# Sparse feed-forward: the first product, too, as seven block products of 256 columns

## What was changed

The first product of a task becomes seven products of 256 x 256 x 256, two matmuls of 256 columns each for every product, in four parts (2, 2, 2 and 1 products) placed between the other steps of the loop. GpSimd forms four sums of blocks of the layer's input once for each group (step Z), into the half of HT that held the context, and four sums of blocks of the weights once for each set. VectorE makes the other blocks with five additions of 256 columns; ScalarE copies the first product and takes the relu. The load of the paired context, which wants that half of HT, moves from step FC to the last task.

```diff
     def feed_forward_0(self, tasks, before_last):
-        def f1(task):
...
-            task.f1.pp = self.alternate("pp", 2)
+        def f1(task, part):
...
+            s.pp = []
+            for k in range(2 * part, min(2 * part + 2, 7)):
+                s.pp += self.use("pp", ("act",) if k in (0, 2) else ("dve",), 1)
+            task.pp += s.pp
...
             if following:
-                f1(following)
+                f1(following, 0)
             if done:
                 f4(done, 0)
             if following:
                 fz(following)
+                f1(following, 1)
...
             f2(task)
-            if not following:
+            if following:
+                f1(following, 2)
+            else:
                 before_last(0)
             if done:
                 f4(done, 2)
             f3(task)
+            if following:
+                f1(following, 3)
             if done:
                 f4(done, 3)
...
                 if st.kind == "FC":
                     sp.wait_ge(full["pp"], st.pp_before)
+                if st.kind == "F4" and st.task is ffn_tasks[-1] and st.part == 0:
+                    sp.wait_ge(full["pp"], st.task.pp[-1].n + 1)
                     load_paired(0)
                     load_paired(1)
...
+                if st.kind == "Z":
+                    b11, b12, b21, b22 = x_blocks(st.group)
+                    t = x_sums(st.group)
+                    pool.wait_ge(full["pp"], context_read)
+                    pool.wait_ge(by_act["tr"], plan.turned[GROUPS + st.group].tr[-1].act)
+                    pool.tensor_tensor(t[:, 0], b12, b11, ALU.subtract).then_inc(s_tsum, 1)
...
+                if st.kind == "F1" and st.part == 0 and (st.task.first or st.task.group == GROUPS - 1 and st.task.sub + 1 < FSETS):
...
+                    pool.wait_ge(s_w[wset % 2], loaded[wset])
+                    pool.tensor_tensor(t[:, 0], a21, a22, ALU.add).then_inc(s_w1sum, 1)
...
-                if st.kind == "F1" and st.task.first:
+                if st.kind == "F1" and st.part == 0 and st.task.first:
                     pool.wait_ge(s_held, 3 * GROUPS)
                     pool.memset(VB[:, :, :], 0.0).then_inc(s_vzero, 1)
...
+                    if st.part == 0:
+                        act.activation(relu_held[:, r, :], src[:, 0:256], ACT.Copy).then_inc(by_act["pp"], 1)
+                    else:
+                        act.activation(relu_flat[:, r, 0:256], src[:, 0:256], ACT.Relu).then_inc(by_act["pp"], 1)
+                if st.kind == "F1" and st.part == 3:
+                    act.wait_ge(by_dve["pp"], st.pp[0].dve)
+                    act.activation(relu_flat[:, st.task.n % 2, 256:1024], relu_flat[:, st.task.n % 2, 256:1024],
+                                   ACT.Relu).then_inc(s_relu, 1)
...
-                    dve.tensor_scalar(relu[:, task.n % 2, 1, :], bank("pp", task.f1.pp[1])[:, :], 0.0, None,
-                                      ALU.max).then_inc(by_dve["pp"], 1)
+                        dve.tensor_tensor(dst, other, bank("pp", u)[:, 0:256], ALU.add).then_inc(by_dve["pp"], 1)
...
+                    pairs = ((a11, b11), (s[:, 1], t[:, 1]), (a12, b21), (s[:, 2], t[:, 2]), (s[:, 0], t[:, 0]),
+                             (a22, t[:, 3]), (s[:, 3], b22))
+                    if st.part == 0:
+                        pe.wait_ge(s_w[task.wset % 2], loaded[task.wset])
+                    for k, u in enumerate(st.pp, 2 * st.part):
+                        a, b = pairs[k]
+                        ps = take("pp", u)
+                        if k == 1:
+                            pe.wait_ge(s_w1sum, 4 * task.sub + 2)
+                            pe.wait_ge(s_tsum, 4 * task.group + 2)
+                        if k == 3:
+                            pe.wait_ge(s_w1sum, 4 * task.sub + 4)
+                            pe.wait_ge(s_tsum, 4 * task.group + 4)
+                        fresh = k not in (2, 5, 6)
+                        for c in range(2):
+                            ins = pe.matmul(ps[:, 0:256], a[:, c, :], b[:, c, :], start=fresh and c == 0, stop=True,
+                                            skip_group_check=True)
+                        ins.then_inc(full["pp"], 1)
```

More of the change, by code:

```diff
@@ L407, in feed_forward_0 @@
     def feed_forward_0(self, tasks, before_last):
-        def f1(task):
[L409 to L415, removed]
-            task.f1.pp = self.alternate("pp", 2)
+        def f1(task, part):
+            if part == 0:
+                if task.sub == 0 and task.group >= 2:
+                    self.need(task)
+                    self.low_rank(task.group)
+                task.n = self.ffns
+                self.ffns += 1
+                task.f1 = self.add("F1", task=task, part=0)
+                task.f1.sc = self.use("sc", ("dve",), 2)
+                task.pp = []
+                s = task.f1
+            else:
+                s = self.add("F1", task=task, part=part)
+            s.pp = []
+            for k in range(2 * part, min(2 * part + 2, 7)):
+                s.pp += self.use("pp", ("act",) if k in (0, 2) else ("dve",), 1)
+            task.pp += s.pp
         def fz(task):
@@ L434, in f4 @@
             self.set_done[task.wset] = self.count("ou")
-        f1(tasks[0])
+        f1(tasks[0], 0)
         fz(tasks[0])
+        for part in range(1, 4):
+            f1(tasks[0], part)
         for i, task in enumerate(tasks):
@@ L603, in decoder_kernel @@
         cross_sum = AUX[:, 2048:4096].rearrange("p (g n) -> p g n", g=GROUPS)
+        relu_flat = OTf.rearrange("p (r n) -> p r n", r=2)
+        relu_held = SUMf[:, 2048:2560].rearrange("p (r n) -> p r n", r=2)
         blkmax = sums
@@ L651, in w2_sums, with w1_sums, x_sums, x_blocks @@
             return wslot(wset)[:, 2048:3072].rearrange("p (k n) -> p k n", k=4)
+        def w1_sums(wset):
+            return wslot(wset)[:, 3072:4096].rearrange("p (k c n) -> p k c n", k=4, c=2)
+        def x_sums(group):
+            return HT[:, :, group * GT:(group + 1) * GT].rearrange("p k (c n) -> p k c n", c=2)
+        def x_blocks(group):
+            at = TOK + group * GT
+            return [HT[:, 2 * r:2 * r + 2, at + h:at + h + 256] for r in range(2) for h in (0, 256)]
+        def w1_blocks(w1):
+            return [w1[:, 2 * r:2 * r + 2, c * P:(c + 1) * P] for c in range(2) for r in range(2)]
         def held_of(group):
@@ L724, in decoder_kernel @@
         s_wsum = sem("w2_sums_ready")
+        s_w1sum = sem("w1_sums_ready")
+        s_tsum = sem("x_block_sums_ready")
+        s_relu = sem("relu_done")
         s_xsum = sem("cross_sum_added")
@@ L757, in decoder_kernel @@
         stage3 = [t for t in cross_tasks if t.stage == 3]
-        ffn_tasks = [st.task for st in steps if st.kind == "F1"]
+        ffn_tasks = [st.task for st in steps if st.kind == "F1" and st.part == 0]
+        context_read = next(st for st in steps if st.kind == "FC").pp_before
         gate_tasks = [st.task for st in steps if st.kind == "G1" and st.part == 0]
@@ L1010, in _ @@
                     pool.tensor_tensor(SUM[:, 6], b21, SUM[:, 5], ALU.subtract).then_inc(s_osw, 1)
-                if st.kind == "F1" and st.task.first:
+                if st.kind == "Z":
[4 more added lines that the diff above has]
+                    pool.tensor_tensor(t[:, 0], b12, b11, ALU.subtract).then_inc(s_tsum, 1)
+                    pool.wait_ge(s_tsum, 4 * st.group + 1)
+                    pool.tensor_tensor(t[:, 1], b22, t[:, 0], ALU.subtract).then_inc(s_tsum, 1)
+                    pool.tensor_tensor(t[:, 2], b22, b12, ALU.subtract).then_inc(s_tsum, 1)
+                    pool.wait_ge(s_tsum, 4 * st.group + 2)
+                    pool.tensor_tensor(t[:, 3], b21, t[:, 1], ALU.subtract).then_inc(s_tsum, 1)
+                if st.kind == "F1" and st.part == 0 and (st.task.first or st.task.group == GROUPS - 1 and st.task.sub + 1 < FSETS):
+                    sub = st.task.sub + (not st.task.first)
+                    wset = st.task.wset + (not st.task.first)
+                    a11, a12, a21, a22 = w1_blocks(ffn_weights(wslot(wset))[0])
+                    t = w1_sums(wset)
+                    pool.wait_ge(s_w[wset % 2], loaded[wset])
+                    pool.tensor_tensor(t[:, 0], a21, a22, ALU.add).then_inc(s_w1sum, 1)
+                    pool.wait_ge(s_w1sum, 4 * sub + 1)
+                    pool.tensor_tensor(t[:, 1], t[:, 0], a11, ALU.subtract).then_inc(s_w1sum, 1)
+                    pool.tensor_tensor(t[:, 2], a11, a21, ALU.subtract).then_inc(s_w1sum, 1)
+                    pool.wait_ge(s_w1sum, 4 * sub + 2)
+                    pool.tensor_tensor(t[:, 3], a12, t[:, 1], ALU.subtract).then_inc(s_w1sum, 1)
+                if st.kind == "F1" and st.part == 0 and st.task.first:
                     pool.wait_ge(s_held, 3 * GROUPS)
                     pool.memset(VB[:, :, :], 0.0).then_inc(s_vzero, 1)
-                if st.kind == "F1" and st.task.group == 0:
```

(58 more changed lines are left out.)

## The program it belongs to

```python
inter = xf @ c1_w.T @ c2_w.T                      # xf: 2048 x 512, inter: 2048 x 1792
blk = inter.reshape(B * T, n_blocks, SPARSITY)    # 56 blocks of 32
idx = jnp.argmax(blk, axis=-1) + jnp.arange(0, INTER, SPARSITY)
w1_g = w1[idx]
w2_g = w2t[idx]
h = jax.nn.relu(jnp.einsum('bkm,bm->bk', w1_g, xf))
out = jnp.einsum('bk,bkm->bm', h, w2_g)
```

## Where the time went without the edit

| what | value |
| --- | --- |
| median of three runs | 3654.64 us (3654.03 to 3654.65) |
| the profiled execution | 3654.93 us, span 3653.0 us |
| TensorE (PE) busy | 3536.3 us, 97% of the span |
| VectorE (DVE) busy | 2048.3 us, 56% |
| ScalarE (ACT) busy | 1099.5 us, 30% |
| GpSimd (POOL) busy | 1112.2 us, 30% |
| the chain that ended last | PE 90%, DVE 6%, issue 2%, ACT 1%, POOL 1% |
| mean granted TensorE clock | 0.991 of full speed |

### Profiler output for the unedited kernel

The page is one execution under the profiler, slowest core; times in us unless marked ns, Lnnn a source line. Parts: engine busy times, 40 slices in busy tenths (PEclk is TensorE's granted clock), DMA queues, the critical chain, the costliest instruction groups (busy, mean ns, idle before and its releaser), DMA issues.

```text
span 3653.0 us, 43694 instructions
## 1 busy us (share of the span) xinstructions
PE 3536.3 (97%) x16188; PEld 2285.3 (63%) x16216; DVE 2048.3 (56%) x3467; ACT 1099.5 (30%) x2011; POOL 1112.2 (30%) x1144
## 2 busy tenths in 40 slices
PE   7999999999999999989999799999999999999997
PEld 5665677667667667656666566565666655555554
DVE  6784444444444444455666877643443355788865
ACT  2443322222222232211111144333332234444420
POOL 4455343444444344412222355310100011112211
PEclk9999999999999999999999899999999999999998
DMA  4001000000000000100000100010010000111101
GB/s 184 30 1 41 1 30 1 30 1 29 26 4 30 1 30 1 35 16 12 23 12 28 36 13 1 1 51 12 22 33 1 1 12 24 35 35 46 35 18 46
DMA packets 83598, 90.05 MB, mean 25 GB/s; under 512 B 28321, under 2 KB 59425, under 8 KB 82753
## 3 DMA queue, kind: packets, MB, share of 16 engines
q1 hardware_dynamic: 83392, 87.28, 7.8%
HBM read 83.07 MB, written 4.19 MB: 24 GB/s over the span
## 4 chain that ended last, share of the span: by engine, by line
PE 90%; DVE 6%; issue 2%; ACT 1%; POOL 1%; DMA 0%; SPq 0%; DVEq 0%; POOLq 0%; another core or an unknown queue 0%; ACTq 0%
PE pp L1662 43%; PE ou L1816 11%; PE ou L1662 6%; PE sc L1662 5%; PE ou L1897 5%; PE ou L1928 5%; PE sc L1743 3%; PE tr L1761 3%; PE ou L1778 2%; PE ou L1795 1%; PE sc L1750 1%; PE sc L1732 1%; DVE small L1459 1%; PE sc L1861 1%; PE tr L1830 1%
## 5 line engine op out<-in xcount | busy, mean ns | idle before, releaser
L1662 PE MATMUL pp<-HT,W 128*128 128x512 f32 (+2 forms) x3904 | 1327.8, 493 | 23.8 <-DMA HT<-x_T 13.9
L1662 PEld LDWEIGHTS pp<-HT,W 128*128 128x128 f32 (+1 forms) x3904 | 632.1, 190 | 590.2 <-issue 581.7
L994 POOL TENSOR_TENSOR E<-E,small 128x512 f32<-128x512 f32 x256 | 264.1, 1052 | 1129.1 <-DVE small L1355 1129.1
L966 POOL TENSOR_TENSOR SW<-SW,AUX 128x512 f32<-128x512 f32 x160 | 203.6, 1273 | 382.2 <-ACT SW L1104 382.1
L1103 ACT ACTIVATE SW<-pp 64x512 f32<-64x512 f32 x160 | 95.2, 595 | 656.8 <-PE pp L1662 656.8
L1662 PE MATMUL ou<-W,OT 128*128 128x512 f32 x640 | 285.4, 593 | 0.9 <-ACT OT L1248 0.6
L1109 ACT ACTIVATE E<-E 128x512 f32<-128x512 f32 x256 | 160.2, 629 | 404.1 <-DVE E L1461 402.8
L1662 PEld LDWEIGHTS pp<-W,HT 128*128 128x128 f32 x2304 | 267.4, 192 | 17.0 <-issue 15.8
L1662 PE MATMUL pp<-W,HT 128*128 128x128 f32 (+1 forms) x2304 | 269.8, 275 | 0.0
L1404 DVE TENSOR_TENSOR QT<-pp,AUX 128x512 f32<-128x512 f32 x128 | 88.2, 690 | 304.8 <-ACT SW L1104 304.8
L1459 DVE TENSOR_REDUCE small<-sc 128x8 f32<-128x512 f32 (+1 forms) x256 | 175.9, 687 | 85.1 <-PE sc L1732 46.0
(11 more groups left out here) (176 smaller groups left out, 5162.6 us busy)
## 6 DMA issues: line engine op xcount, KB each, us to landing
W<-cross_q SPq DMA_DIRECT2D x8, 1024.0 KB, 5.5
W<-cross_o SPq DMA_DIRECT2D x8, 1024.0 KB, 8.3
HT<-x_T SPq DMA_DIRECT2D x4, 1024.0 KB, 11.6
X<-x_tok SPq DMA_DIRECT2D x4, 1024.0 KB, 15.9
HT<-ctx_T SPq DMA_DIRECT2D x4, 1024.0 KB, 16.0
HT<-ctx_T SPq DMA_DIRECT2D x16, 256.0 KB, 4.7
out<-X SPq DMA_DIRECT2D x4, 1024.0 KB, 4.3
W<-w1T SPq DMA_DIRECT2D x7, 512.0 KB, 3.9
```

What stands on the lines that cost most here:

```text
L966: pool.tensor_tensor(sw3, sw3, sinv, ALU.mult).then_inc(s_swsin, 1)
L994: pool.tensor_tensor(e3, e3, rinv[:, n % 4, 0:blocks].unsqueeze(2).to_broadcast([P, blocks, 512 // blocks]), ALU.mult).then_inc(s_prob, 1)
L1662: ins = pe.matmul(ps, lhsT, rhs, start=i == 0, stop=i == len(pairs) - 1)
```

## Forecast, written ahead of the run

It took TensorE and the task loop through `hsel` and GpSimd's sums as tied; tasks -3 to +3 us, start +6 and last set 1 or 2 more gave about +7 us, 3661 us, range 3653 to 3670.

## Measured

The kernel needs nearly the same time, 0.45% more.

The changed kernel takes 3672.03 us (median of 5 runs, 3667.33 to 3675.26), the kernel before 3654.64 us beside it. The ratio is 1.0045, with a 95% interval of 1.003 to 1.0059: slower by 17.4 us. The profiled execution took 3668.69 us.

A forecast was written before the change was run, and what follows sets the result against it.

The forecast's parts named there:

- The tasks: In the 28 tasks, TensorE's saved 0.7 us becomes waiting for GpSimd's sums; period stays 15.1 us, total -3 to +3 us.
- VectorE finds room: In each task, VectorE's additions, about 1.4 us more, fit beside its other work without lengthening the period.
- The start: At the layer's start, the second block waits for GpSimd's weight sums behind the layer norm's step, 9.6 us; counted as +6 us.
- some 3 come back: At the layer's start, some 3 of the 9.6 us lost are regained, as TensorE waited a little later anyway.
- The last set: At the layer's end, VectorE's heavier last set costs 1 or 2 us more.

## Looking back

### Why the prediction was wrong

**The main cause.** The kernel became 17.4 us slower because the start of the layer got 17.9 us longer: from the layer's first matmul to the first second product 46.4 instead of 28.5 us. The new sums and additions of GpSimd, VectorE and ScalarE stand in the common list behind a layer norm's work on the same engines, so TensorE waited 9.5 us for GpSimd's weight sums and 4.3 us for transposes whose copies stood behind a relu that waited for VectorE's normalising, and after each wait its products ran at half clock. With the weight sums moved ahead of the norm, the start took 38.0 us and the kernel 3663.6; with the addition that the relu waits for moved ahead as well, 34.4 and 3661.2 us. Of the 5.9 us by which the start is then still longer, the trace shows a wait of 3.85 us for VectorE's first addition and slow products; no run took that wait away. The saving of TensorE's work in every task did not make up for the start, because none of it reached the period, the time from one task's second product to the next.

**The tasks: right.** The prediction said that seven blocks save 0.7 us of TensorE's work in a task, and that the period stays at 15.1 us, because the second product waits for GpSimd's sums of the masked hidden units (`hsel`) and TensorE would only run dry earlier. Measured were 15.16 us after 15.14, with TensorE 13.0 us less busy in the same 300 us and idle for 0.64 us ahead of each second product. This was shown by moving work, not only argued: with two of the blocks moved behind the count of ties (step F3), and the last one behind the last part of the second product, they fill that wait; the period fell to 14.28 us and the kernel took 3651.7 us, 20.3 less. That is 0.86 us under the 15.14 us of before, so the saving was a little larger than the 0.7 us counted. With that move and both moves at the start it took 3636.3 us.

**VectorE finds room: right in the tasks.** The prediction held that VectorE's additions fit beside its other work. They do there (1.1 us more of work in a task, where 1.4 were counted), as the period of 14.28 us shows. At the start of the layer they do not, as the next point says.

**The start: the right mechanism, the wrong size.** The step that failed is the +6 us counted for the start. The prediction found the wait of the second block for the weight sums and gave it 9.6 us, which was nearly exact (9.51 us). But it then counted only +6 us, since "some 3 come back, as TensorE waited a little later anyway". Some 3 us did come back: ahead of the first count of ties stand 13 blocks of 0.87 us instead of four halves of a product of 3.43 us, which is 2.5 us less work, and a wait of 1.04 us there is gone. Two things were left out, and they are the difference between +6 and the measured +17.9. The first is the clock. The granted clock was 0.50 from 1615 to 1623 us, that is 1.2 instead of 2.4 GHz, while TensorE first stood idle and then worked, and a block took 2.04 instead of 1.03 us; from 1623 to 1632 us it was 0.73. The Trainium skill ("TensorE: Matmul & The Clock Gate", What's actually happening) says that "the default state is throttled, and activity releases the throttle"; the trace agrees, with half clock after the idle stretch and full clock again by 1632 us. Worked out from these stretches, some 8.8 us of work at half clock cost 4.4 us. So the start was 10.7 us longer up to the first count of ties: about 9.5 + 4.4 - 3. The second is the order on VectorE and ScalarE: the block that VectorE adds last was placed behind the step that normalises the layer norm's rows, ScalarE's relu behind that addition, and the copies of the transposes behind the relu. This chain cost another 7.2 us: the transposes waited 4.31 us instead of 0.25, and they and the low-rank product behind them ran at half clock, 1.97 instead of 1.14 and 6.24 instead of 3.59 us. The Trainium skill ("PSUM — Partial Sum Buffer", Engine vs sequencer instructions) has the queues of these engines as strictly first in, first out, and the relu's 6.12 us of waiting, with the copies starting only behind it, agree.

**The last set.** One or two us were allowed for the layer's end; from the last full period to the last second product the trace shows 0.7 us more than before (a lag of 18.7 us at 2025.68 and of 19.4 at 2088.84).

**The sum.** With +18 in place of +6 at the start, the same terms give about 3673 us; measured were 3672.0. That they come so close is in part chance. Between the profiled executions the difference is only 13.9 us: the lag of 19.4 us at the layer's end shrinks to 16.0 us by 2320 us and to 14.3 by 2602 us, where both kernels do the same work, among others because the granted clock of single stretches differs (0.98 before and 1.00 after from 2500 to 2600 us). That part is no effect of the change that the runs could show. As the lag does not grow there, the later load of the paired context shows no cost either.

### What to carry to other kernels

Where an engine's products just cover a wait for another engine's work, making them cheaper gains nothing until the order of the work is changed with them: count what stands between the step that starts the wait and the step that ends it, and move work into it. Work that is added to engines with a common list inherits everything that stands ahead of it in the list, so look at the first turn of a loop separately, where the stage before still has its tail on the same engines. And price an idle stretch of TensorE with the slow products behind it, not by its length alone.

### What the runs showed of the hardware

Not the length of the two waits but the sum of wait and slow clock surprised. After the wait of 9.5 us the products ran at half clock up to 1627.8 us or so (granted clock 0.59 from 1627 to 1628 us, 1.00 in the next), which is 8.8 us of work. Even the wait of 3.85 us that was left when the weight sums came early was followed by a granted clock of 0.59 from 1619 to 1623 us, in which TensorE was busy throughout. The length of a wait alone does not tell: with the relu moved ahead, too, waits of 1.23 and 0.89 us ahead of the low-rank product were followed by 0.58 from 1636 to 1638 us, and the product took 5.29 us; with all three moves, waits of 1.00 and 0.89 us were followed by 1.00 from 1634 to 1638 us, and it took 3.59 us. Where the period had a wait of only 0.6 us a task, the granted clock stayed at 1.00 over 300 us.
